# Step sizes from two float32r products instead of one float32 product, B and C turned by transposes, and weights awaited where they are first used

## The chip, the cores and the metric

The kernel runs on one core of a Trainium2 chip. The metric is the device time of one execution in microseconds (us), the median of three runs. TensorE is called PE, VectorE DVE, ScalarE ACT, GpSimd POOL, and SyncE, which only issues transfers here, SP.

## The reference, cut to what matters

```python
x = L0_attn_x                                  # (8, 2048, 512), float32
x = x + 0.5 * ffn(layernorm(x))                # FFN 1
x = x + attn(layernorm(x))                     # a state space layer
x = x + 0.5 * ffn(layernorm(x))                # FFN 2, same weights

def ffn(x):                                    # x_prev is x one token earlier, 0 at a sequence's start
    xr = mu_r * x + (1.0 - mu_r) * x_prev
    xk = mu_k * x + (1.0 - mu_k) * x_prev
    return sigmoid(xr @ W_r.T) * (square(relu(xk @ W_k.T)) @ W_v.T)

def attn(x):
    dt_r, Bm, C = split(x @ x_proj_w.T + x_proj_b, [64, 80])
    dt = softplus(dt_r @ dt_proj_w.T + dt_proj_b)        # the step sizes, (tokens, 512)
    A = -exp(A_log)                                      # (512, 16)
    # for each of 16 states n: h[t] = exp(dt*A[:,n])[t] * h[t-1] + (dt*x)[t] * Bm[t,n]
    return sum over n of h[t, :, n] * C[t, n]
```

## The kernel before, in words

The 16384 tokens are cut into 32 chunks of 512 tokens, four chunks to a sequence. The program is written out by hand as a software pipeline of rounds i = -1 to 34. A full round works on several chunks at once: FFN 1 and the projections of chunk i, the 16 states of the scan of chunk i-1, FFN 2 of chunk i-2, and the first layernorm of chunk i+1. A round has 64 phases, and each engine has its own list of work for each phase. One state n of the scan takes four phases, one for each group g of 128 channels.

What each engine does for the scan: ACT makes the decays `dec` (L496); POOL makes the driving terms `dbx`, one instruction a state (L451), two to three states ahead; DVE scans (L627), 64 times a round; PE turns the states by transposes into `h_tok` (L734), four to a turn; DVE multiplies two of a state's four token tiles by C and adds them to `xs` (L644); ACT multiplies the other two by C into a buffer `weighed` (L571), and POOL has a DMA add that buffer to `xs` (L461), one DMA a state. Each of these DMAs waits for the one before it to land. There are `W_DEEP` = 2 such buffers, so ACT waits, before it fills a buffer, for the DMA of two states earlier.

The other work is the table `ORDER` of pieces: K, R, V are the three products of an FFN (1 or 2), T and Z transposes of a normalized chunk, P the projection (96 outputs), C the turning of the B and C rows, D the step sizes. PE fills a bank of PSUM with a piece; the banks are a ring of four, freed in that order. `timetable` spreads the pieces over PE's phases by `PE_COST`, and then places ACT's, DVE's and POOL's parts at fixed distances (`LATER`, `LN_LATER`).

The places that matter below:
- **D.** ACT takes P's bank as `dt_r` (64 rows, L552) and `bc_t` (32 rows, L554). PE then turns `bc_t` by four small products with the identity (C, L776), and makes the four banks of D by one product each of `w_dt` and `dt_r` (L779); a 65th row of ones carries `dt_proj_b`. ACT copies each bank to `dt` (L559) and then runs one softplus over all four (L578), with a change of its table ahead of it and one behind it. Only then come `u` (POOL) and the next chunk's decays.
- **The statistics of the third layernorm** (kind 2, for FFN 2). DVE takes `bn_stats` of the four token tiles (L665). The third and the fourth wait until the last of the chunk's 16 DMAs has landed. The distance `LN_LATER` = 11 puts the first three into phase 11 of a round. POOL then makes scale and shift of them (L409 to L416), in its slot for state 5.
- **The ends of the second FFN.** DVE makes `gate` (L693), POOL adds it to `xs` (L423).
- **The start.** SP issues all weights, then the first two chunks of x; PE, ACT and POOL wait for all 11 weight transfers, and POOL scales `w_v` ahead of all other work.

Of the kernel before, what the change touches and what calls it, by code (L numbers as in the profile page):

```python
# [4 lines left out]

F32 = mybir.dt.float32
ALU = mybir.AluOpType
ACT = mybir.ActivationFunctionType

P = 128  # L10
T = 512
TT = T // P
# [9 lines left out]
DBX_DEEP = 3  # L22
W_DEEP = 2

PER_BATCH = 4
WEIGHTS_LOADED = 16 * 11
AHEAD = 1
# [4 lines left out]
LOAD_AT = 6  # L32
LN_LATER = 11
PHASES = 4 * N


def some(piece, lag, *ks):
# [34 lines left out]

LATER = dict(T=0, Z=1, K=1, R=1, V=0, P=1, C=0, D=1, mix=1)
SOFTPLUS_LATER = 1
# [31 lines left out]
def timetable():  # L106
# [102 lines left out]
def macaron_kernel(nc, x, ident, wr_t, wk_t, wv_t, mu_r, mu_k, xp_t, xp_b, dt_t, dt_b, a_log, scratch, out):  # L209
# [5 lines left out]
    with ExitStack() as ctx:  # L215
# [13 lines left out]
        w_x = sb("w_x", [P, DG, PROJ])  # L229
        w_dt = sb("w_dt", [RANK + 1, D])  # L230
        b_x = sb("b_x", [PROJ, 1])
# [16 lines left out]
        z_t = sb("z_t", [P, DG, T])  # L248
        dt_r = sb("dt_r", [RANK + 1, T])
# [3 lines left out]
        u = sb("u", [P, DG, T])  # L253
        b_all = sb("b_all", [P, 2, BG, T])
        dbx = sb("dbx", [P, DBX_DEEP, DG, T])
        h = sb("h", [P, H_DEEP, DG, T])
        weighed = sb("weighed", [P, W_DEEP, TT - 1, D])
        state = sb("state", [P, N, DG])
# [8 lines left out]
        h_tok = ps("h_tok", [P, 2, 512])  # L267

        weights_in = sem("weights_in")
        consts = sem("consts")  # L270
        a_exp = sem("a_exp")
# [13 lines left out]
        x_added = sem("x_added")  # L285
        dt_ready = sem("dt_ready")
        u_ready = sem("u_ready")
        dbx_ready = sem("dbx_ready")
# [49 lines left out]
        def _(sp):  # L338
            for dst, src in ((eye[:], ident), (mu[:, 0], mu_r), (mu[:, 1], mu_k), (b_x[:], xp_b),
                             (neg_a[:], a_log), (w_k[:], wk_t), (w_r[:], wr_t), (w_v[:], wv_t), (w_x[:], xp_t),  # L340
                             (w_dt[0:RANK, :], dt_t), (w_dt[RANK:RANK + 1, :], dt_b)):
                sp.dma_start(dst, src).then_inc(weights_in, 16)
# [6 lines left out]

            def dram_chunk(tensor, j):  # L350
                return tensor[j].rearrange("(t p) d -> p t d", p=P)

            def body(it):
                for group in range(2, N // BG):
                    if group == STORE_AT and it.has(3):
                        j = it.i - 3

                        sp.wait_ge(x_added, TT * (ffn_number(1, j) + 1))
                        sp.dma_start(dram_chunk(out, j), xs[:, j % RING]).then_inc(stored, 16)
                    if group == LOAD_AT and it.has(-1):  # L360
# [3 lines left out]
                        sp.dma_start(xs[:, j % RING], dram_chunk(x, j)).then_inc(x_in[j % RING], 16)  # L364
                    if it.has(1):

                        sp.wait_ge(dbx_ready, after(N * (it.i - 1) + BG * (group - 1)))
                        load_b(it.i - 1, group)
                if it.has(0):
                    j = it.i  # L370

                    sp.wait_ge(*read_through(it, j, "P", 0))
# [17 lines left out]
        def _(pool):  # L390
            pool.memset(zero[:], 0.0)
            pool.memset(eps[:], EPS)
            pool.memset(minus_half[:], -0.5)
            pool.memset(minus_one[:], -1.0)
            pool.memset(ones[:], 1.0)
            pool.memset(mixed[:, :, :, T:T + 1], 0.0)
            pool.wait_ge(weights_in, WEIGHTS_LOADED)
            pool.tensor_scalar(one_mu[:], mu[:], -1.0, 1.0, ALU.mult, ALU.add)
            pool.tensor_scalar(w_v[:], w_v[:], 0.25, None, ALU.mult).then_inc(consts, 1)
            pool.wait_ge(a_exp, 1)  # L400
            pool.tensor_scalar(neg_a[:], neg_a[:], -1.0, None, ALU.mult).then_inc(consts, 1)

# [50 lines left out]
            def accumulate(j, m):  # L453
# [5 lines left out]
                if k > 0:  # L459
                    pool.wait_ge(landed, 16 * k)  # L460
                pool.dma_start(xs[:, j % RING, first:TT], weighed[:, k % W_DEEP, first - 1:TT - 1],  # L461
                               accum_op=ALU.add).then_inc(landed, 16)

            def body(it):
                for slot in range(N):
# [8 lines left out]
                    if 0 <= j < chunks:  # L474
                        accumulate(j, m)
                if it.has(0):
                    driving_terms(it, it.i)
# [5 lines left out]
        def _(act):  # L483
            act.wait_ge(weights_in, WEIGHTS_LOADED)
            act.activation(neg_a[:], neg_a[:], ACT.Exp).then_inc(a_exp, 1)
            act.wait_ge(consts, 3)

# [25 lines left out]
            def read_bank(it, j, piece, k, step):  # L513
# [35 lines left out]
                elif what == "Z":  # L549
                    act.copy(z_t[:, k], src).then_inc(free, 1)  # L550
                elif what == "P" and step == 0:
                    act.activation(dt_r[0:RANK, :], src[0:RANK], ACT.Identity, bias=b_x[0:RANK])  # L552
                elif what == "P":
                    act.activation(bc_t[:], src[RANK:PROJ], ACT.Identity, bias=b_x[RANK:PROJ]).then_inc(free, 1)  # L554
                elif what == "C":
                    act.copy(bc_tok[:, j % 2], src[:, 0:TT * 2 * N].rearrange("p (t c) -> p t c", t=TT)).then_inc(
                        free, 1)
                elif what == "D":
                    act.copy(dt[:, j % 2, k], src).then_inc(free, 1)  # L559

            def weigh(it, j, unit):
# [7 lines left out]
                if k >= W_DEEP:  # L569
                    act.wait_ge(landed, 16 * (k - W_DEEP + 1))  # L570
                act.activation(weighed[:, k % W_DEEP, t - 1], h_tok[:, unit % 2], ACT.Copy,  # L571
                               scale=bc_tok[:, j % 2, t, N + m:N + m + 1]).then_inc(weighed_done, 1)
# [17 lines left out]
            def body(it):  # L590
                for phase in range(PHASES):
# [9 lines left out]
                    for piece, k, step, j in it.due(act_share[phase]):  # L601
# [4 lines left out]
                        else:  # L606
                            read_bank(it, j, piece, k, step)

            program(act, body)
# [3 lines left out]
        def _(dve):  # L613
            dve.memset(dt_r[RANK:RANK + 1, :], 1.0).then_inc(consts, 1)
            dve.wait_ge(consts, 3)

# [59 lines left out]
            def mix(it, j, piece, k, step):  # L676
# [19 lines left out]
            def body(it):  # L696
                for phase in range(PHASES):
# [8 lines left out]
                    for piece, k, step, j in it.due(dve_share[phase]):  # L706
                        if piece[0] == "S":
                            statistics(it, j, KIND[piece[1]], step)
                        if piece[0] == "T":
                            mix(it, j, piece, k, step)  # L710
                        if piece[0] == "V":
                            gate_value(it, j, piece[1], k)
# [5 lines left out]
        def _(pe):  # L718
            pe.wait_ge(weights_in, WEIGHTS_LOADED)
            pe.wait_ge(consts, 3)  # L720

# [28 lines left out]
            def fill_bank(it, j, piece, k, step):  # L750
                f, b = fills[j, piece, k], bank(j, piece, k)
                what, dst = piece[0], ring[:, bank(j, piece, k)]
                cols = slice(k * P, (k + 1) * P)
                if step == 0:

                    if (at := after(f // RING)) is not None:
# [11 lines left out]
                    if what == "C":  # L768

                        pe.wait_ge(*read_through(it, j, "P", 0))  # L770
# [65 lines left out]
```

## Time and profile before

| what | value |
|---|---|
| time of three runs | 4301.97 us median (4301.26 to 4302.2) |
| the profiled execution's own time | 4299.79 us |
| its span | 4298.0 us |
| granted TensorE clock, mean | 0.982 |
| busy share: PE, DVE, POOL, ACT | 95%, 89%, 81%, 76% |
| `u` of a chunk starts (POOL) | at 352.29 us, and 29 rounds later at 4081.66 us |

One round of the middle is thus 128.6 us. The busy shares count an engine as busy while any instruction is in it; PE's matmuls overlap, so its share says little about how much room there is. What decides is which engine waits for which at which place of a round.

### The profile page before, as it was taken

How to read it: one execution, taken by the hardware profiler on the slowest of the kernel's cores; microseconds unless marked ns; L12 is line 12 of the kernel's file. 1: busy time of each engine (PE TensorE's matmuls, PEld its weight loads, DVE VectorE, ACT ScalarE, POOL GpSimd, SP SyncE). 2: the span in 40 equal slices, each digit the busy share in tenths (PEclk: the TensorE clock that was granted, in tenths of full speed). 3: DMA queues.
4: the chain of work that ended last, by engine and by line, in shares of the span. 5: the costliest groups of instructions: out<-in, count | busy, mean ns of one | idle time of the engine just before them, and what ended most of it. 6: DMA issues, size and time to landing. Idle time of an engine off the chain costs nothing.

```text
span 4298.0 us, 52335 instructions
## 1 busy us (share of the span) xinstructions
PE 4082.0 (95%) x16640; PEld 2271.8 (53%) x16640; DVE 3844.0 (89%) x4705; ACT 3246.1 (76%) x5314; POOL 3482.6 (81%) x2314
## 2 busy tenths in 40 slices
PE   5789999999999999999999999999999999999976
PEld 2455555555555555555555555555555555555543
DVE  1889999999999999999999999999999999999993
ACT  2777778777788777878777878777878777878762
POOL 1878888888888888888888888888888888888882
PEclk8899999999999999999999999999999999999978
DMA  1445545555445554544545544545444555544552
GB/s 58 101 103 116 118 97 120 125 116 116 117 104 115 123 115 116 121 105 109 123 118 117 120 106 108 123 115 120 116 110 104 123 119 116 117 116 99 115 116 49
DMA packets 183892, 477.80 MB, mean 111 GB/s; under 512 B 18561, under 2 KB 18817, under 8 KB 183234
## 3 DMA queue, kind: packets, MB, share of 16 engines
q0 software_dynamic: 73728, 268.47, 32.9%
q1 hardware_dynamic: 109890, 205.99, 15.1%
q8 instruction: 134, 2.20, 0.2%
q14 instruction: 140, 1.15, 0.1%
HBM read 171.35 MB, written 34.60 MB: 48 GB/s over the span
## 4 chain that ended last, share of the span: by engine, by line
PE 41%; DVE 26%; issue 10%; DMA 10%; POOL 6%; ACT 6%; DVEq 0%; SPq 0%; POOLq 0%; ACTq 0%
PE ring L782 28%; DVE h L627 12%; DMA xs<-weighed 10%; PE h_tok L734 9%; DVE mixed L681 6%; DVE xs L644 5%; POOL dbx L451 3%; PE ring L779 3%; POOL xs L423 2%; DVE stats L665 2%; ACT xn L587 2%; DVE gate L693 1%; ACT dec L496 1%; ACT weighed L571 1%; PE ring L776 1%
## 5 line engine op out<-in xcount | busy, mean ns | idle before, releaser
L451 POOL TENSOR_TENSOR dbx<-u,b_all 128x2048 f32<-128x2048 f32 x512 | 2436.9, 4760 | 1.0 <-DMA b_all<-scratch_b 0.9
L627 DVE TENSOR_TENSOR_SCAN h<-dec,state,dbx 128x512 f32<-128x512 f32 x1536 | 1908.4, 1267 | 106.3 <-ACT dec L496 95.4
L496 ACT ACTIVATE dec<-dt,neg_a 128x512 f32<-128x512 f32 x2048 | 1410.3, 692 | 586.5 <-DVE h L627 580.2
L734 PEld LDWEIGHTS h_tok<-eye,h 128*128 128x128 f32 x8192 | 1010.5, 142 | 1109.3 <-issue 805.4
L734 PE MATMUL h_tok<-eye,h 128*128 128x128 f32 x8192 | 1255.2, 277 | 79.6 <-ACT weighed L571 40.9
L782 PE MATMUL ring<-mixed,w_k 128*128 128x512 f32 x2048 | 1001.0, 600 | 29.8 <-DVE mixed L681 29.8
L782 PE MATMUL ring<-w_r,mixed 128*128 128x512 f32 x2048 | 1000.3, 594 | 15.8 <-ACT z_t L550 15.8
L782 PE MATMUL ring<-w_v,key 128*128 128x512 f32 x2048 | 982.0, 595 | 10.2 <-DVE gate L693 10.0
L571 ACT ACTIVATE weighed<-h_tok,bc_tok 128x512 f32<-128x512 f32 x1024 | 695.5, 679 | 281.3 <-DMA xs<-weighed 181.7
L644 DVE SCALAR_TENSOR_TENSOR xs<-h_tok,bc_tok,xs 128x512 f32<-128x512 f32 x1024 | 744.5, 727 | 85.9 <-PE h_tok L734 83.7
L423 POOL TENSOR_TENSOR xs<-xs,gate 128x512 f32<-128x512 f32 x256 | 351.2, 1374 | 402.5 <-DVE gate L693 402.2
L627 DVE TENSOR_TENSOR_SCAN h<-dec,dbx 128x512 f32<-128x512 f32 x512 | 605.0, 1207 | 47.9 <-ACT dec L496 44.3
L461 POOL DMA_DIRECT2D xs<-weighed x512 | 490.9, 959 | 184.8 <-DMA xs<-weighed 127.7
L782 PEld LDWEIGHTS ring<-w_v,key 128*128 128x128 f32 x2048 | 345.4, 190 | 242.4 <-issue 223.3
L782 PEld LDWEIGHTS ring<-mixed,w_k 128*128 128x128 f32 x2048 | 341.8, 192 | 245.4 <-issue 245.2
L782 PEld LDWEIGHTS ring<-w_r,mixed 128*128 128x128 f32 x2048 | 340.5, 190 | 216.2 <-issue 193.3
L681 DVE SCALAR_TENSOR_TENSOR mixed<-ring,mu,mixed 128x512 f32<-128x512 f32 x512 | 356.0, 738 | 40.9 <-ACT mixed L534 40.8
L534 ACT ACTIVATE mixed<-ring,one_mu 128x512 f32<-128x512 f32 x512 | 321.6, 697 | 28.2 <-PE ring L773 26.2
L587 ACT ACTIVATE xn<-xs,shift,rstd 128x512 f32<-128x512 f32 x384 | 299.0, 805 | 36.3 <-POOL shift L416 36.3
L437 POOL TENSOR_TENSOR state<-h,ones 128x4 f32<-128x4 f32 x509 | 227.0, 446 | 109.1 <-DVE h L627 107.0
L665 DVE BATCH_NORM_STATS2 stats<-xs 128x6 f32<-128x512 f32 x384 | 249.0, 678 | 55.9 <-DMA xs<-weighed 35.0
L773 PE MATMUL ring<-eye,xn 128*128 128x128 f32 x1536 | 219.7, 282 | 70.4 <-ACT xn L587 51.5
(45 smaller groups left out, 1966.6 us busy)
## 6 DMA issues: line engine op xcount, KB each, us to landing
xs<-weighed POOLq DMA_DIRECT2D x512, 512.0 KB, 5.0
b_all<-scratch_b SPq DMA_DIRECT2D x512, 256.0 KB, 3.3
xs<-in_x SPq DMA_DIRECT2D x32, 1024.0 KB, 5.7
out_y<-xs SPq DMA_DIRECT2D x32, 1024.0 KB, 5.7
w_k<-in_wk_t SPq DMA_DIRECT2D x1, 1024.0 KB
w_r<-in_wr_t SPq DMA_DIRECT2D x1, 1024.0 KB
w_v<-in_wv_t SPq DMA_DIRECT2D x1, 1024.0 KB
scratch_b<-bc_t SPq DMA_DIRECT2D x64, 16.0 KB
```

The source lines that it names most:

```text
L423: pool.tensor_tensor(xs[:, j % RING, t], xs[:, j % RING, t], gate[:, t], ALU.add).then_inc(x_added, 1)
L451: pool.tensor_tensor(dbx[:, (N * j + n) % DBX_DEEP], u[:], b_n, ALU.mult).then_inc(dbx_ready, 1)
L461: pool.dma_start(xs[:, j % RING, first:TT], weighed[:, k % W_DEEP, first - 1:TT - 1], accum_op=ALU.add).then_inc(landed, 16)
L496: act.activation(dec[:, unit % 2], dt[:, j % 2, g], ACT.Exp, scale=neg_a[:, g, n:n + 1]).then_inc(dec_ready, 1)
L571: act.activation(weighed[:, k % W_DEEP, t - 1], h_tok[:, unit % 2], ACT.Copy, scale=bc_tok[:, j % 2, t, N + m:N + m + 1]).then_inc(weighed ...
L587: act.activation(xn[:, t], xs[:, j % RING, t], ACT.Identity, scale=rstd[:, kind, t:t + 1], bias=shift[:, kind, t:t + 1]).then_inc(normed[k ...
L627: dve.tensor_tensor_scan(h[:, (N * j + n) % H_DEEP, g], dec[:, unit % 2], dbx[:, (N * j + n) % DBX_DEEP, g], 0.0 if j % PER_BATCH == 0 els ...
L644: dve.scalar_tensor_tensor(out=xs[:, j % RING, t], in0=h_tok[:, unit % 2], scalar=bc_tok[:, j % 2, t, N + m:N + m + 1], in1=xs[:, j % RING ...
L665: dve.bn_stats(stats[:, kind, step], xs[:, j % RING, step]).then_inc(bn_done[kind], 1)
L681: ins = dve.scalar_tensor_tensor(out=dst, in0=ring[:, b], scalar=mu[:, step, k:k + 1], in1=dst, op0=ALU.mult, op1=ALU.add)
L734: ins = pe.transpose(h_tok[:, unit % 2, g * P:(g + 1) * P], h[:, (N * j + m) % H_DEEP, g, t * P:(t + 1) * P], eye[:])
L782: ins = pe.matmul(dst[0:PROJ] if what == "P" else dst, stationary, moving, start=(step == 0), stop=(step == PE_STEPS[what] - 1))
```

## The change

- **D:** `dt_r` has 128 rows now. ACT writes the upper 64 (rounded to float32r), and a new DVE instruction (`low_half`) writes what rounding cut off into the lower 64. The weights are split likewise once, at the start, into `w_dt_high` and `w_dt_low`, with `dt_proj_w` on both halves of the partitions. Each bank of D is the sum of two float32r products. The row of ones is gone; ACT adds the bias while it takes the bank (an ACTIVATE with a bias per partition instead of a COPY).
- **C:** four `transpose` instead of four products with the identity.
- **Waits:** C waits for a new semaphore `projected`; D waits for the lower half.
- **Buffers:** `W_DEEP` 3 instead of 2, of two token tiles each instead of three.
- **Order:** R1's third piece stands behind V1's first one; `LN_LATER` is 10 instead of 11.
- **Start:** the first chunk of x is loaded ahead of the weights; PE waits for each weight where it first uses it; POOL and ACT prepare weights behind the first layernorm.

```diff
-W_DEEP = 2
+W_DEEP = 3
...
-LN_LATER = 11
+LN_LATER = 10
...
-         + some("R1", 0, 0, 1, 2)
+         + some("R1", 0, 0, 1)
          + some("V1", 0, 0)
-         + some("R1", 0, 3)
+         + some("R1", 0, 2, 3)
...
+        if p == "P":
+            read_at[p, k] = place(dve, read_at[p, k] + LATER["low"], p, k, 0)
...
+            load_x(0)
+            for dst, src in ((eye[:], ident), (mu[:, 0], mu_r), (mu[:, 1], mu_k)):
+                sp.dma_start(dst, src).then_inc(first_in, 16)
+            sp.dma_start(w_k[:], wk_t).then_inc(w_k_in, 16)
+            sp.dma_start(w_r[:], wr_t).then_inc(w_r_in, 16)
...
+            def prepare_weights():
+                pool.wait_ge(weights_in, WEIGHTS_LOADED)
+                pool.tensor_scalar(w_v[:], w_v[:], 0.25, None, ALU.mult).then_inc(consts, 1)
+                pool.wait_ge(w_dt_rounded, 1)
+                pool.tensor_tensor(w_dt_low[:].bitcast(F32R), w_dt_raw, w_dt_high[:], ALU.subtract).then_inc(consts, 1)
...
-                    act.activation(dt_r[0:RANK, :], src[0:RANK], ACT.Identity, bias=b_x[0:RANK])
+                    act.activation(dt_r[0:RANK, :].bitcast(F32R), src[0:RANK], ACT.Identity, bias=b_x[0:RANK])
...
-                    act.copy(dt[:, j % 2, k], src).then_inc(free, 1)
+                    act.activation(dt[:, j % 2, k], src, ACT.Identity, bias=b_dt[:, k:k + 1]).then_inc(free, 1)
...
+            def low_half(it, j):
+
+                b = bank(j, "P", 0)
+                dve.wait_ge(projected, j + 1)
+                dve.scalar_tensor_tensor(out=dt_r[RANK:P, :].bitcast(F32R), in0=ring[0:RANK, b], scalar=b_x[0:RANK],
+                                         in1=dt_r[0:RANK, :], op0=ALU.add, op1=ALU.subtract).then_inc(done[b], 1)
...
-            pe.wait_ge(weights_in, WEIGHTS_LOADED)
-            pe.wait_ge(consts, 3)
+            pe.wait_ge(first_in, FIRST_LOADED)
...
-                        ins = pe.matmul(dst[:, t * 2 * N:(t + 1) * 2 * N], bc_t[:, t * P:(t + 1) * P],
-                                        eye[0:2 * N, 0:2 * N], start=True, stop=True)
+                        ins = pe.transpose(dst[:, t * 2 * N:(t + 1) * 2 * N], bc_t[:, t * P:(t + 1) * P],
+                                           eye[0:2 * N, 0:2 * N])
...
-                    ins = pe.matmul(dst, w_dt[:, cols], dt_r[:], start=True, stop=True)
+                    moving = dt_r[:].bitcast(F32R)
+                    pe.matmul(dst, w_dt_high[:, cols].bitcast(F32R), moving, start=True, stop=False)
+                    ins = pe.matmul(dst, w_dt_low[:, cols].bitcast(F32R), moving, start=False, stop=True)
```

What this moves, engine by engine. First DVE, phases 8 to 13 of a round, where the statistics of the third layernorm stand (`h` is a scan, `xs` a sum, `stats` the statistics). Before:

```order
L627 SCALAR_TENSOR_TENSOR h<-dec,state,dbx 128x512 x2
L644 SCALAR_TENSOR_TENSOR xs<-h_tok,bc_tok,xs 128x512
L627 SCALAR_TENSOR_TENSOR h<-dec,state,dbx 128x512
L665 BN_STATS stats<-xs 128x6 x3
L627 SCALAR_TENSOR_TENSOR h<-dec,state,dbx 128x512
L644 SCALAR_TENSOR_TENSOR xs<-h_tok,bc_tok,xs 128x512
L665 BN_STATS stats<-xs 128x6
L672 MEMSET spare 128x1
L674 BN_AGGR mean_var<-stats 128x2 x4
```

And in the changed kernel (its own line numbers), the same place:

```order
L663 SCALAR_TENSOR_TENSOR h<-dec,state,dbx 128x512 x2
L680 SCALAR_TENSOR_TENSOR xs<-h_tok,bc_tok,xs 128x512
L701 BN_STATS stats<-xs 128x6 x3
L663 SCALAR_TENSOR_TENSOR h<-dec,state,dbx 128x512
L701 BN_STATS stats<-xs 128x6
L708 MEMSET spare 128x1
L710 BN_AGGR mean_var<-stats 128x2 x4
```

One scan (state 2, group 3) stood ahead of the three statistics and stands behind them now; the fourth and the aggregation stand ahead of the next scan and sum. POOL's scale and shift move with them, from its slot for state 5 to that for state 4, ahead of one `weighed` DMA and one `dbx`.

PE at C and D (phases 50 to 53). Before:

```order
L776 MATMUL ring<-eye,bc_t 128x32 x4
L734 MATMUL h_tok<-eye,h 128x128 x4
L779 MATMUL ring<-dt_r,w_dt 128x512 x2
L734 MATMUL h_tok<-eye,h 128x128 x4
L779 MATMUL ring<-dt_r,w_dt 128x512 x2
L734 MATMUL h_tok<-eye,h 128x128 x4
```

And in the changed kernel, the first half of it:

```order
L830 MATMUL ring<-eye,bc_t 128x32 x4
L778 MATMUL h_tok<-eye,h 128x128 x4
L834 MATMUL ring<-dt_r,w_dt_high 128x512
L835 MATMUL ring<-dt_r,w_dt_low 128x512
L834 MATMUL ring<-dt_r,w_dt_high 128x512
L835 MATMUL ring<-dt_r,w_dt_low 128x512
```

Each product has become two; nothing else moves there. On DVE the new instruction stands alone behind the scan of phase 49:

```order
L663 SCALAR_TENSOR_TENSOR h<-dec,state,dbx 128x512
L726 SCALAR_TENSOR_TENSOR dt_r<-ring,b_x,dt_r 64x512
L663 SCALAR_TENSOR_TENSOR h<-dec,state,dbx 128x512
L680 SCALAR_TENSOR_TENSOR xs<-h_tok,bc_tok,xs 128x512
L663 SCALAR_TENSOR_TENSOR h<-dec,state,dbx 128x512 x2
```

The instructions around it are those of before.

## Rows read from the trace of the kernel before

**Rows 1.** The page, part 4: chain that ended last, by engine

```profile
PE 41%; DVE 26%; issue 10%; DMA 10%; POOL 6%; ACT 6%; DVEq 0%; SPq 0%; POOLq 0%; ACTq 0%
```

**Rows 2.** The chain in order of time, one round: start us, us, what

```profile
2044.46 1.27 POOL xs L423
...
2050.92 6.19 DMA xs<-weighed
...
2057.64 8.01 DMA xs<-weighed
```

**Rows 3.** Timeline of DVE, same round: start us, us, what, count, [idle before <-releaser]

```profile
2065.68 0.69 DVE L665 BATCH_NORM_STATS2 stats<-xs 128x6 f32<-128x512 f32 x1 [1.20 <-DMA xs<-weighed]
...
2069.23 2.43 DVE L627 TENSOR_TENSOR_SCAN h<-dec,state,dbx 128x512 f32<-128x512 f32 x2
```

**Rows 4.** Waits between 352 and 4081 us: total us, times, longest us

```profile
DVE stats L665 <- DMA xs<-weighed: 20.5, 22, 1.6
...
ACT bc_tok L556 <- PE ring L776: 11.2, 23, 1.9
...
DVE gate L693 <- PE ring L782: 5.9, 11, 1.1
```

**Rows 5.** The chain in order of time at C and D, one round earlier

```profile
2011.65 1.00 PE ring L776 x8
...
2013.24 1.72 PE ring L779 x4
```

**Rows 6.** Timeline of ACT at C and D, to the first decay behind the softplus

```profile
2141.61 0.27 ACT L556 COPY bc_tok<-ring 128x128 f32<-128x128 f32 x1 [0.43 <-PE ring L776]
...
2144.06 1.08 ACT L559 COPY dt<-ring 128x512 f32<-128x512 f32 x2
...
2146.46 0.69 ACT L571 ACTIVATE weighed<-h_tok,bc_tok 128x512 f32<-128x512 f32 x1 [0.72 <-PE h_tok L734]
...
2148.73 1.28 ACT L578 ACT_TABLE_LOAD   x1
...
2153.25 0.69 ACT L496 ACTIVATE dec<-dt,neg_a 128x512 f32<-128x512 f32 x1
```

**Rows 7.** Timeline of DVE at C and D

```profile
2139.92 1.28 DVE L627 TENSOR_TENSOR_SCAN h<-dec,state,dbx 128x512 f32<-128x512 f32 x1 [0.70 <-ACT dec L496]
...
2149.48 0.75 DVE L644 SCALAR_TENSOR_TENSOR xs<-h_tok,bc_tok,xs 128x512 f32<-128x512 f32 x1 [2.06 <-PE h_tok L734]
...
2154.07 1.28 DVE L627 TENSOR_TENSOR_SCAN h<-dec,state,dbx 128x512 f32<-128x512 f32 x1 [1.86 <-ACT dec L496]
```

**Rows 8.** Groups of instructions: count | busy us, mean ns of one | idle before

```profile
L414 POOL TENSOR_TENSOR rstd<-rstd,minus_half 128x4 f32<-128x4 f32 x96 | 99.2, 1033 | 7.5
...
L559 ACT COPY dt<-ring 128x512 f32<-128x512 f32 x128 | 69.0, 595 | 2.7 <-PE ring L779 2.7
...
L552 ACT ACTIVATE dt_r<-ring,b_x 64x512 f32<-64x512 f32 x32 | 21.7, 678 | 3.2 <-PE ring L782 3.2
```

**Rows 9.** Timeline of all engines, 0 to 40 us

```profile
0.73 0.40 SPq L342 DMA_DIRECT2D eye<-in_ident  x1
...
20.67 2.47 DVE L665 BATCH_NORM_STATS2 stats<-xs 128x6 f32<-128x512 f32 x4 [19.30 <-POOL neg_a L401]
...
36.96 3.75 PE L782 MATMUL ring<-mixed,w_k 128*128 128x512 f32 x4 [4.75 <-DVE mixed L681]
```

**Rows 10.** DMA issues: KB each, median us from issue to landing

```profile
xs<-weighed POOLq DMA_DIRECT2D x512, 512.0 KB, 5.0
...
xs<-in_x SPq DMA_DIRECT2D x32, 1024.0 KB, 5.7
```

**Rows 11.** The chain in order of time, round 0

```profile
101.91 4.75 PE ring L779 x8
```

**Rows 12.** Timeline of POOL, the same round as rows 2

```profile
2066.94 0.89 POOL L461 DMA_DIRECT2D xs<-weighed  x1 [3.70 <-ACT weighed L571]
...
2096.89 1.27 POOL L423 TENSOR_TENSOR xs<-xs,gate 128x512 f32<-128x512 f32 x1 [2.99 <-DVE gate L693]
```

More of the change, by code:

```diff
@@ L6 @@
 F32 = mybir.dt.float32
+F32R = mybir.dt.float32r
 ALU = mybir.AluOpType
@@ L22 @@
 DBX_DEEP = 3
-W_DEEP = 2
+W_DEEP = 3
 PER_BATCH = 4
-WEIGHTS_LOADED = 16 * 11
+FIRST_LOADED = 16 * 3
+WEIGHTS_LOADED = 16 * (6 + DG)
 AHEAD = 1
@@ L248, in macaron_kernel @@
         z_t = sb("z_t", [P, DG, T])
-        dt_r = sb("dt_r", [RANK + 1, T])
+        dt_r = sb("dt_r", [P, T])
         bc_t = sb("bc_t", [2 * N, T])
@@ L256, in macaron_kernel @@
         h = sb("h", [P, H_DEEP, DG, T])
-        weighed = sb("weighed", [P, W_DEEP, TT - 1, D])
+        weighed = sb("weighed", [P, W_DEEP, TT - 2, D])
         state = sb("state", [P, N, DG])
@@ L267, in macaron_kernel @@
         h_tok = ps("h_tok", [P, 2, 512])
+        first_in = sem("first_in")
+        w_k_in = sem("w_k_in")
+        w_r_in = sem("w_r_in")
         weights_in = sem("weights_in")
+        constants = sem("constants")
+        one_mu_ready = sem("one_mu_ready")
         consts = sem("consts")
@@ L359, in body @@
                         sp.dma_start(dram_chunk(out, j), xs[:, j % RING]).then_inc(stored, 16)
-                    if group == LOAD_AT and it.has(-1):
+                    if group == LOAD_AT and it.has(-1) and it.i >= 0:
                         j = it.i + 1
@@ L390, in _ @@
         def _(pool):
[L391 to L401, printed above, removed]
+            pool.memset(zero[:], 0.0).then_inc(constants, 1)
+            pool.memset(eps[:], EPS).then_inc(constants, 1)
+            pool.memset(minus_half[:], -0.5).then_inc(constants, 1)
+            pool.memset(minus_one[:], -1.0).then_inc(constants, 1)
+            pool.memset(ones[:], 1.0).then_inc(constants, 1)
+            pool.memset(mixed[:, :, :, T:T + 1], 0.0).then_inc(constants, 1)
+            pool.wait_ge(constants, 6)
+            pool.wait_ge(first_in, FIRST_LOADED)
+            pool.tensor_scalar(one_mu[:], mu[:], -1.0, 1.0, ALU.mult, ALU.add).then_inc(one_mu_ready, 1)
+            def prepare_weights():
[3 more added lines that the diff above has]
+                pool.tensor_tensor(w_dt_low[:].bitcast(F32R), w_dt_raw, w_dt_high[:], ALU.subtract).then_inc(consts, 1)
+                pool.wait_ge(a_exp, 1)
+                pool.tensor_scalar(neg_a[:], neg_a[:], -1.0, None, ALU.mult).then_inc(consts, 1)
             def scale_and_shift(it, j, kind):
@@ L460, in accumulate @@
                     pool.wait_ge(landed, 16 * k)
-                pool.dma_start(xs[:, j % RING, first:TT], weighed[:, k % W_DEEP, first - 1:TT - 1],
+                pool.dma_start(xs[:, j % RING, first:TT], weighed[:, k % W_DEEP, first - 2:TT - 2],
                                accum_op=ALU.add).then_inc(landed, 16)
@@ L475, in body @@
                         accumulate(j, m)
+                if it.i == -1:
+                    prepare_weights()
                 if it.has(0):
@@ L483, in _, with prepare_decays @@
         def _(act):
-            act.wait_ge(weights_in, WEIGHTS_LOADED)
-            act.activation(neg_a[:], neg_a[:], ACT.Exp).then_inc(a_exp, 1)
-            act.wait_ge(consts, 3)
+            act.wait_ge(one_mu_ready, 1)
+            def prepare_decays():
+                act.wait_ge(weights_in, WEIGHTS_LOADED)
+                act.copy(w_dt_high[:].bitcast(F32R), w_dt_raw).then_inc(w_dt_rounded, 1)
+                act.activation(neg_a[:], neg_a[:], ACT.Exp).then_inc(a_exp, 1)
+                act.wait_ge(consts, 3)
             def decay(it, j, unit):
@@ L551, in read_bank @@
                 elif what == "P" and step == 0:
-                    act.activation(dt_r[0:RANK, :], src[0:RANK], ACT.Identity, bias=b_x[0:RANK])
+                    act.activation(dt_r[0:RANK, :].bitcast(F32R), src[0:RANK], ACT.Identity, bias=b_x[0:RANK])
                 elif what == "P":
-                    act.activation(bc_t[:], src[RANK:PROJ], ACT.Identity, bias=b_x[RANK:PROJ]).then_inc(free, 1)
+                    act.activation(bc_t[:], src[RANK:PROJ], ACT.Identity, bias=b_x[RANK:PROJ]).then_inc(
+                        projected, 1)
                 elif what == "C":
@@ L570, in weigh @@
                     act.wait_ge(landed, 16 * (k - W_DEEP + 1))
-                act.activation(weighed[:, k % W_DEEP, t - 1], h_tok[:, unit % 2], ACT.Copy,
+                act.activation(weighed[:, k % W_DEEP, t - 2], h_tok[:, unit % 2], ACT.Copy,
                                scale=bc_tok[:, j % 2, t, N + m:N + m + 1]).then_inc(weighed_done, 1)
@@ L613, in _ @@
         def _(dve):
-            dve.memset(dt_r[RANK:RANK + 1, :], 1.0).then_inc(consts, 1)
-            dve.wait_ge(consts, 3)
+            dve.wait_ge(first_in, FIRST_LOADED)
             def scan(it, j, n, g):
@@ L710, in body @@
                             mix(it, j, piece, k, step)
+                        if piece == "P":
+                            low_half(it, j)
                         if piece[0] == "V":
@@ L754, in fill_bank @@
                 if step == 0:
+                    if (j, k) == (0, 0) and what == "K":
+                        pe.wait_ge(w_k_in, 16)
+                    if (j, k) == (0, 0) and what == "R":
+                        pe.wait_ge(w_r_in, 16)
+                    if (j, k) == (0, 0) and what == "V":
+                        pe.wait_ge(weights_in, WEIGHTS_LOADED)
+                        pe.wait_ge(consts, 3)
                     if (at := after(f // RING)) is not None:
@@ L768, in fill_bank @@
                     if what == "C":
+                        pe.wait_ge(projected, j + 1)
+                    if what == "D" and k == 0:
                         pe.wait_ge(*read_through(it, j, "P", 0))
```

27 lines of the change are left out of this document (18 added, 9 removed).

## The prediction

> **What bounds the kernel now.** I read the chain that ended last first, since the busy shares name no winner: PE holds 41% of it, DVE 26%, transfers 10% [rows 1]. So no engine is the bound all round; the bound changes hands within a round of 128.6 us. Then I followed the chain through one round, and each engine's timeline where it changes hands. Four stretches matter.
>
> First, the turn of the round. DVE's last gates release POOL's last add at 2044.46; POOL then issues the last `weighed` DMAs of a chunk one after another, and the last two take 6.19 and 8.01 us to land [rows 2]. DVE has to wait for the last landing ahead of its third statistic and stands idle for 1.20 us until 2065.68 [rows 3]. This is no accident of one round: it happens 22 times in 29 rounds, 20.5 us in total [rows 4]. Behind the landing DVE works without a pause until K2 can start. So whatever stands behind that landing on DVE counts in full.
>
> Second, from K2 to Z PE is dense and paces DVE; the change has nothing there.
>
> Third, C and D. PE's stretch is dense: eight short instructions for C in 1.00 us, and four for D in 1.72 us, then four more behind a turn; a product of D is two instructions, each 0.43 us behind the one before [rows 5]. ACT waits for it twice, 0.43 us ahead of `bc_tok` and 0.72 us ahead of a `weighed`, and then goes without a pause through the copies to the softplus (its table change begins at 2148.73) and the first decay behind it at 2153.25 [rows 6]. DVE waits for both: 2.06 us for a turn of PE's, then 1.86 us for that decay [rows 7]. The reader should see that these two waits stand in a row: take the first away and DVE merely arrives earlier at the second. The end of this stretch is ACT's decay at 2153.25, not PE.
>
> Fourth, the start: nothing useful runs until DVE's first statistics at 20.67, and the first product of K1 starts at 36.96 [rows 9].
>
> **The change part by part.** The sum is made against the profiled execution's own 4299.79 us, 2.2 us under the median of the three runs.
>
> D and C on PE. Today's D is four products of two instructions each, 8 x 0.43 = 3.44 us a round [rows 5]. The new D is eight products. No product of one pass stands in the trace, so I bound it: it can take as long as one of today's instructions (0.43 us, no gain), or half of it if today's instruction holds two passes (0.215 us, gain 1.72 us a round). A loss, should each product be two instructions again, would be 3.44 us; the description speaks against it. I take 0.215. C's eight instructions, 1.00 us for all, become four transposes: gain 0.5. PE thus gains 2.2 us a round.
> The Trainium skill bears on the price of a pass: "FP8 and Floating Point Precision", section TensorE Precision Notes, states that true FP32 takes four passes through the array, so by it one pass is a quarter of 0.86 us, 0.215 us (an estimate from that page); no run shown here has a single pass.
>
> What ACT gets of it. Its waits for PE were 0.39 us ahead of `bc_tok` (11.2 us over 29 rounds [rows 4]) and 0.72 us ahead of `weighed` [rows 6]; both go, since PE is 0.5 and then 1.4 us and more ahead of them. Against this, four takings of a bank now add a bias. The nearest rows: a copy of a bank takes 595 ns, the ACTIVATE with a bias that fills `dt_r` 678 ns [rows 8], so 83 ns more each; at worst nothing of it overlaps the next instruction, which would make 678 against the 0.48 us at which two copies follow each other [rows 6], 0.2 us each. I take 83 ns, 0.33 us in all. The first decay behind the softplus comes 0.39 + 0.72 - 0.33 = 0.78 us earlier. That is what a round gains here, not 2.2.
>
> `low_half` on DVE: one 64x512 instruction of about 0.7 us (as the sums, 0.75 [rows 7]). It stands behind the scan of phase 49, where DVE waits 0.70 us for ACT's decay anyway [rows 7], and PE reaches D only behind C, which ended for ACT at 2141.61 [rows 6], so the half would be done 1 us and more ahead of D even with C half as long. I take 0; if that cover were gone, 0.7.
>
> The third statistics, one phase earlier. The last landing hangs on POOL's adds and the two DMAs, and none of it moves. A third `weighed` buffer lets ACT run ahead, and DVE then arrives at its wait earlier, but the landing is the same. Behind the landing there is now one scan more, 1.2 us (two take 2.43 [rows 3]). In the 7 rounds in which DVE did not wait it costs a little less; I take 1.15 us a round. From below: 0, if the landing came 1.2 us earlier. From above: a whole phase of the round, 128.6 / 64 = 2.0 us.
>
> V1's first piece ahead of R1's third: the wait of `gate` for PE, 5.9 us over 29 rounds [rows 4], 0.2 us a round, goes.
>
> The third buffer itself: ACT's waits for a landing go, but all they delayed was DVE ahead of its own wait for the landing. I count 0.
>
> The start. The first load is issued at 0.73 [rows 9] and takes 5.7 us to land [rows 10]; so the first statistics start near 6.4 instead of 20.67, and all up to K1 follows as before: 14.3 us gained. The weights' preparation moves behind the first layernorm on POOL and ACT, and lies beside the mixing of the first chunk and K1's first products; with weights and vector work as before it ends before ACT takes K1's first bank, and if it did not, the start would give back what it is late. In round 0 nothing covers D: the chain holds 4.75 us of D [rows 11] and then the last copy; with faster products ACT's four takings set the pace, and I take 2.5 us off.
>
> Sum over 31 rounds with D beside a scan, and 31 with the third statistics beside one: 31 x (1.15 - 0.2 - 0.78) = +5.3 us. With -14.3 and -2.5 it is -11.5: 4288.3 for a profiled execution, 4290 for the median.
>
> **The rivals.**
> *A. The landing comes earlier, so the statistics cost nothing.* For it: the DMAs take 6.19 and 8.01 us here [rows 2], against 5.0 in the median of all 512 [rows 10], so a small shift of a store or a load could shorten them. Against: POOL's program ahead of them is unchanged. The time: 31 x 1.15 = 36 less, 4254.
> *B. PE is the bound after all and gives all of its gain:* 31 x 2.2 = 68 instead of the round's +5, 4217. Against it stand DVE's two waits in a row [rows 7].
> *C. POOL is held by the earlier statistics (slower).* Place: POOL's slot for state 4. Its scale and shift now stand ahead of the next `weighed` DMA, which went out at 2066.94 [rows 12]. The statistics would end at 2065.68 + 0.7 for the third, 1.2 for the scan and 1.2 for the rest = 2068.8; the longest of the four small instructions takes 1033 ns [rows 8], and I put all four at 2 us, so the DMA and all behind it are 3.9 us later. It decides as soon as POOL's lag is more than the idle time it meets later, 2.99 us ahead of the third add of FFN 1 [rows 12]: the second layernorm then starts 0.9 us later, 31 x 0.9 = 28 us: 4318. If the lag meets no idle time at all, far more.
> *D. The products in float32r bring nothing.* ACT then keeps some 0.45 us of its wait: 31 x 0.45 = 14, 4304.
>
> **How the numbers follow.** My forecast 0.40, A 0.20, B 0.05, C 0.25, D 0.10. Less than about 0.2% (8.6 us) can't be told from no change with this kernel, so faster means below 4293.4, slower above 4310.6. The forecast's own range is 4275 to 4312 (bias 0.2 instead of 0.083 us a taking: +15; `low_half` uncovered: up to +20; the landing's price 0.8 or 1.3): faster 0.22, same 0.16, slower 0.02. A and B are faster, C slower, D mostly same (0.08). In all: faster 0.47, same 0.24, slower 0.29. The range leaves out B and C's far end: 4250 to 4325.
>
> **What would show it.** Right: K1's first product near 22.7 us; DVE's wait for the landing grown from 0.7 to about 3 us a round and everything behind it a scan later; DVE's wait for PE at C and D gone and its wait for the decay behind the softplus grown to over 3 us; PE idle more than before, although it has less to do; rounds of the middle within 0.5 us of 128.6. Wrong: a last landing less than 20 us behind POOL's last add (A), DVE without a wait behind the softplus (B), POOL's second and third adds of FFN 1 late by over 3 us and Z's statistics waiting (C), D's products 0.43 us apart (D).

## The result, and the profile after

| kernel | median us | lowest to highest | runs |
|---|---|---|---|
| before | 4300.77 | 4294.83 to 4305.37 | 9 |
| changed | 4315.01 | 4310.71 to 4325.44 | 9 |

The changed kernel takes 1.0035 times as long (95% interval 1.0024 to 1.0045): 14 us slower. The forecast was 11.5 us faster. The profiled execution took 4313.82 us, at a mean granted TensorE clock of 0.980 (0.982 before). That mean hides something, which is told behind experiment 5.

Where did it go? POOL's start of `u` cuts the program into rounds:

| stretch (from one start of `u` to the next) | before us | after us | difference |
|---|---|---|---|
| to the first | 110.65 | 94.59 | -16.1 |
| first to second, second to third | 241.65 | 236.36 | -5.3 |
| 29 rounds, each | 128.60 | 129.74 | 29 x 1.14 = +33.1 |
| from the last to the end | 216.3 | 218.5 | +2.2 |

That adds up to the 14 us. The start gave nearly what was forecast. The second row was not forecast, and part of it can be the clock: in the first of these two rounds it was granted at its lower level (1.2 GHz) for 38.0 us before and for 34.1 us after. A round of the middle, forecast 0.17 us longer, became 1.14 us longer. A round cut at the starts of named scans on DVE (mean of 27 rounds of the middle) says where:

| phases of the round | before us | after us |
|---|---|---|
| 0 to 28 | 54.84 | 56.77 |
| 48 to 50 (`low_half`) | 3.81 | 3.91 |
| 50 to 56 (C, D, softplus) | 14.18 | 13.28 |

All other stretches are equal within 0.1 us. C and D gained 0.90 us; the turn of the round lost 1.93. The chain on the profile's page moved with it, off PE and onto ACT, POOL and the transfers (compare [rows 1]):

```profile
PE 25%; DVE 23%; ACT 15%; DMA 13%; POOL 13%; issue 12%; DVEq 0%; POOLq 0%; ACTq 0%; SPq 0%
```

First the turn of the round. The chain in order of time, which answers to [rows 2] (start us, us, what):

```profile
2046.01 6.39 DMA xs<-weighed
...
2052.93 7.56 DMA xs<-weighed
2060.51 0.69 DVE stats L701
2061.21 1.18 DVE h L663
```

The last two transfers take about what they took before, and the third statistic still starts as the last one lands. The timeline of DVE behind that landing, which answers to [rows 3]:

```profile
2060.51 0.69 DVE L701 BATCH_NORM_STATS2 stats<-xs 128x6 f32<-128x512 f32 x1 [2.62 <-DMA xs<-weighed]
2061.13 1.27 DVE L663 TENSOR_TENSOR_SCAN h<-dec,state,dbx 128x512 f32<-128x512 f32 x1
2062.31 0.67 DVE L701 BATCH_NORM_STATS2 stats<-xs 128x6 f32<-128x512 f32 x1
...
2063.11 0.38 DVE L710 BATCH_NORM_AGGREGATE mean_var<-stats 128x2 f32<-128x6 f32 x4
2063.41 1.27 DVE L663 TENSOR_TENSOR_SCAN h<-dec,state,dbx 128x512 f32<-128x512 f32 x1
2064.59 0.73 DVE L680 SCALAR_TENSOR_TENSOR xs<-h_tok,bc_tok,xs 128x512 f32<-128x512 f32 x1
```

The wait for the landing has grown to 2.62 us here; about 3 us was forecast. But look at the last line, the sum (L680). It starts 4.08 us behind the landing (2064.59 - 2060.51). Before, one scan stood between the third statistic and that sum, and it started 1.8 us behind. The sum reads `h_tok`, and with it PE gets a bank back. So the timeline of PE in the same stretch:

```profile
2061.36 1.88 PE L838 MATMUL ring<-w_r,mixed 128*128 128x512 f32 x4
2065.47 0.63 PE L778 MATMUL h_tok<-eye,h 128*128 128x128 f32 x4 [2.22 <-DVE xs L680]
```

PE, which was dense here, stands idle for 2.22 us, waiting for the bank. That is no accident of one round; the waits of the 29 rounds (331 to 4093 us; us in total, times, longest):

```profile
DVE stats L701 <- DMA xs<-weighed: 79.5, 29, 3.6
PE h_tok L778 <- DVE xs L680: 67.9, 30, 3.2
...
DVE gate L736 <- PE ring L838: 6.3, 7, 1.0
```

Before, the second line was this:

```profile
PE h_tok L734 <- DVE xs L644: 1.5, 4, 0.4
```

The third line of the changed kernel shows that the wait of `gate` did not go (5.9 us before, [rows 4]).

Then C and D. The timeline of PE, which answers to [rows 5]:

```profile
2138.00 0.43 PE L830 MATMUL ring<-eye,bc_t 32*128 32x32 f32 x4
...
2138.77 0.48 PE L834 MATMUL ring<-dt_r,w_dt_high 128*128 128x512 f32 x1
2139.09 0.39 PE L835 MATMUL ring<-dt_r,w_dt_low 128*128 128x512 f32 x1
2139.32 0.39 PE L834 MATMUL ring<-dt_r,w_dt_high 128*128 128x512 f32 x1
2139.55 0.39 PE L835 MATMUL ring<-dt_r,w_dt_low 128*128 128x512 f32 x1
...
2140.74 0.50 PE L834 MATMUL ring<-dt_r,w_dt_high 128*128 128x512 f32 x1 [0.37 <-ACT gate L582]
```

Read the starts, not the lengths: once under way, float32r products start 0.23 us apart, where an instruction of before took 0.43. The last line shows the next limit: D's third bank waits until ACT's `gate` has freed it. From the first transpose of C to the turn behind D, PE takes 3.73 us instead of 5.37 (mean of 27 rounds). ACT and DVE at the same place, which answer to [rows 6] and [rows 7]:

```profile
2138.66 0.27 ACT L591 COPY bc_tok<-ring 128x128 f32<-128x128 f32 x1
...
2141.37 1.25 ACT L594 ACTIVATE dt<-ring,b_dt 128x512 f32<-128x512 f32 x2
...
2143.12 0.68 ACT L606 ACTIVATE weighed<-h_tok,bc_tok 128x512 f32<-128x512 f32 x1
```

```profile
2136.81 0.74 DVE L726 SCALAR_TENSOR_TENSOR dt_r<-ring,b_x,dt_r 64x512 fp32r<-64x512 f32 x1
...
2145.42 0.75 DVE L680 SCALAR_TENSOR_TENSOR xs<-h_tok,bc_tok,xs 128x512 f32<-128x512 f32 x1 [0.53 <-PE h_tok L778]
...
2150.90 1.28 DVE L663 TENSOR_TENSOR_SCAN h<-dec,state,dbx 128x512 f32<-128x512 f32 x1 [2.74 <-ACT dec L530]
```

ACT's two waits for PE are gone. DVE's first wait fell from 2.06 to 0.53 us and its second grew from 1.86 to 2.74. Of two waits in a row the second takes up much of what the first gives: PE is done 1.64 us earlier, and the stretch is 0.90 us shorter.

Last the start, which answers to [rows 9]; the timeline of all engines:

```profile
7.17 2.47 DVE L701 BATCH_NORM_STATS2 stats<-xs 128x6 f32<-128x512 f32 x4 [7.17 <-DMA mu<-in_mu_k]
...
11.96 1.28 ACT L622 ACT_TABLE_LOAD   x1 [11.96 <-POOL shift L444]
...
24.73 5.89 PE L838 MATMUL ring<-mixed,w_k 128*128 128x512 f32 x7 [4.76 <-DVE mixed L717]
```

The statistics start 13.5 us earlier, K1's first product 12.2 us earlier: the table load of ACT, 1.28 us, now stands on the path between them. The statistics wait for the transfer of `mu`, not for x alone.

### The profile page after: what moved, and what is told of

It is laid out like the page before. It is cut to its first block, busy times and chain, and to the rows that moved or that the text cites. A ratio compares the mean times of both kernels' runs of the same rounds, so it can differ in the third digit from the quotient of the medians.

```text
span 4312.0 us, 52152 instructions
## 1 busy us (share of the span) xinstructions
PE 4021.0 (93%) x16512; PEld 2261.1 (52%) x16512; DVE 3868.5 (90%) x4736; ACT 3266.7 (76%) x5315; POOL 3482.4 (81%) x2315
## 3 DMA queue, kind: packets, MB, share of 16 engines
q14 instruction: 140, 1.15, 0.1%
## 4 chain that ended last, share of the span: by engine, by line
PE 25%; DVE 23%; ACT 15%; DMA 13%; POOL 13%; issue 12%; DVEq 0%; POOLq 0%; ACTq 0%; SPq 0%
PE ring L838 18%; DMA xs<-weighed 13%; DVE h L663 9%; POOL dbx L479 7%; PE h_tok L778 6%; DVE mixed L717 5%; DVE xs L680 4%; ACT dec L530 3%; POOL xs L451 3%; ACT xn L622 3%; ACT weighed L606 3%; DVE stats L701 3%; POOL xs L489 2%; ACT dt L613 1%; DVE gate L736 1%
## 5 line engine op out<-in xcount | busy, mean ns | idle before, releaser
L680 DVE SCALAR_TENSOR_TENSOR xs<-h_tok,bc_tok,xs 128x512 f32<-128x512 f32 x1024 | 747.9, 730 | 43.6 <-PE h_tok L778 43.2
L451 POOL TENSOR_TENSOR xs<-xs,gate 128x512 f32<-128x512 f32 x256 | 361.4, 1413 | 325.8 <-DVE gate L736 325.6
L489 POOL DMA_DIRECT2D xs<-weighed x512 | 500.8, 978 | 124.8 <-DMA xs<-weighed 73.7
```

The lines of the kernel that those rows point to most:

```text
L451: pool.tensor_tensor(xs[:, j % RING, t], xs[:, j % RING, t], gate[:, t], ALU.add).then_inc(x_added, 1)
L680: dve.scalar_tensor_tensor(out=xs[:, j % RING, t], in0=h_tok[:, unit % 2], scalar=bc_tok[:, j % 2, t, N + m:N + m + 1], in1=xs[:, j % RING ...
```

## The experiments

Theory: behind the landing DVE works in its written order, so each instruction that stands there ahead of the sum of phase 12 delays that sum, PE's bank and the round by its own length. The rivals are those of the prediction: POOL held in slot 4 (C), products that bring nothing (D), or that the D and C part itself costs more than it gives.

**1. The statistics back in phase 11.**

```diff
-LN_LATER = 10
+LN_LATER = 11
```

> The changed kernel with LN_LATER back at 11; nothing else undone. Theory (the statistics one phase earlier cost the rounds 1.9 us each, all else together gains): the stretch from a round's start to phase 28 falls from 56.8 us back to about 54.8, a round to 127.8, and the time to 4315 - 31 x 1.9 = 4256, faster than both kernels. Rival (the loss comes from the work that was added to ACT and DVE, the bias and the lower half): the time stays within 10 us of 4315.

Measured: 4250.84 us, ratio to before 0.9888 (0.9873 to 0.9903); a round 127.63 us. So the place of the statistics costs the changed kernel 64 us, 2.11 us a round, and everything else together gains 50. Waits of the 29 rounds:

```profile
DVE stats L701 <- DMA xs<-weighed: 46.4, 29, 2.5
...
PE h_tok L778 <- DVE xs L680: 19.9, 41, 1.8
```

**2. The statistics in phase 10, in the kernel before.**

```diff
-LN_LATER = 11
+LN_LATER = 10
```

> The kernel before with LN_LATER 10 and nothing else. Theory: the statistics alone cost it about what they cost the changed kernel, 31 x 1.9 = 59 us: 4360, 10 us more or less. Rival (they cost only in company of the third buffer, which lets DVE arrive at its wait earlier): under 20 us, 4320 or less.

Measured: 4382.58 us, ratio 1.0194 (1.0179 to 1.021), and a round of 131.33. The direction holds, but it costs 82 us here, not 59, and more than in the changed kernel. Something besides the order costs; experiment 4 splits it.

**3. The changed kernel with POOL's scale and shift back in slot 5 (rival C).**

```diff
-        at = give_pool(at, "N" + kind, 0) + 2
+        at = give_pool(at + (kind == "2"), "N" + kind, 0) + 2
```

> The changed kernel with DVE's order as it is (three statistics in phase 10, the rest in phase 11), but POOL's scale and shift back in its slot for state 5 and ACT's normalizing with it in phases 17 and 18. Theory (the price is paid on DVE and PE, behind the landing): no gain, within 10 us of 4315. Rival (POOL held in its slot for state 4, rival C of the prediction): the loss of 1.9 us a round goes, about 4256.

Measured: 4314.79 us, ratio 1.004 (1.0028 to 1.0053), the changed kernel's own time. POOL does stand and wait in slot 4; the waits of the changed kernel, and then of this one:

```profile
POOL rstd L437 <- DVE mean_var L710: 190.2, 57, 6.2
```

```profile
DVE stats L701 <- DMA xs<-weighed: 76.5, 29, 3.4
PE h_tok L778 <- DVE xs L680: 64.9, 30, 3.0
...
POOL rstd L437 <- DVE mean_var L710: 45.9, 28, 2.0
```

Taking 144 us of POOL's waiting for the statistics away changes nothing, while PE's 65 us stay: rival C is out for this kernel.

**4. Experiment 2 with slot 5.** The edits of 2 and 3 together, in the kernel before.

```diff
-LN_LATER = 11
+LN_LATER = 10
...
-        at = give_pool(at, "N" + kind, 0) + 2
+        at = give_pool(at + (kind == "2"), "N" + kind, 0) + 2
```

> The kernel before with DVE's statistics in phases 10 and 11, but POOL's scale and shift left in its slot for state 5. Theory: with two buffers POOL's slot does cost, since the weighed DMA behind it comes late and ACT waits for its landing; without that, only DVE's order is left, 2.1 us a round as in the changed kernel: 4301 + 31 x 2.1 = 4366, some 16 under the 4383 with the slot for state 4. Rival (two buffers make the order itself dearer): 4383.

Measured: 4346.21 us, ratio 1.0106 (1.0089 to 1.0123). That is neither 4366 nor 4383: with two buffers slot 4 costs 36 us and the order 46. What slot 4 costs shows where ACT waits for the DMA that frees a buffer; experiment 2, then this one:

```profile
ACT weighed L571 <- DMA xs<-weighed: 213.9, 130, 4.0
...
DVE h L627 <- ACT dec L496: 179.6, 185, 2.4
```

```profile
ACT weighed L571 <- DMA xs<-weighed: 155.6, 77, 3.7
...
DVE h L627 <- ACT dec L496: 130.4, 129, 2.1
```

With POOL's work in slot 4, ACT waits 58 us longer for its buffer, and DVE 49 us longer for decays. Rival C is thus a real mechanism in the kernel before, and another edit of the change covers it. The third buffer is the likely one, since ACT's wait for these DMAs is 18.7 us in the changed kernel; no run takes that buffer alone away and leaves slot 4.

**5. Half of the move.** In the changed kernel the first three statistics stay in phase 10, the fourth and the aggregation go to phase 12, behind the sum.

```diff
         for s in range(TT + 1):
...
+            if kind == "2" and s == TT - 1:
+                at = 2 * PHASES + LN_LATER + 2
```

> The changed kernel with the first three statistics in phase 10 as there, but the fourth and the aggregation behind the scan and the sum of phase 12, as before the change; POOL's scale and shift go to the slot for state 5 with them. Theory (of the 1.9 us a round, about 1.1 is the scan that stands behind the landing, and about 0.9 comes from the sum of phase 12, which stands 1.2 us later behind the fourth statistic and the aggregation and keeps PE waiting for its bank): half of the loss goes, 4315 - 31 x 0.9 = 4287. Rival (only POOL's slot matters): about 4256.

Measured: 4286.74 us, ratio 0.9968 (0.9955 to 0.9981), a round of 128.68: half way between the changed kernel and experiment 1. Waits:

```profile
DVE stats L703 <- DMA xs<-weighed: 77.3, 29, 3.5
...
PE h_tok L780 <- DVE xs L682: 42.9, 59, 2.0
```

The wait for the landing is that of the changed kernel; only PE's wait has shrunk. Five kernels, side by side (sum behind landing and PE idle: mean of 27 rounds of the middle; PE's idle time ahead of the turns of these phases):

| kernel | sum behind landing us | PE idle, phase 14, us | PE idle, phases 13 to 17, us | round us |
|---|---|---|---|---|
| experiment 1 | 1.80 | 0.17 | 0.50 | 127.63 |
| experiment 5 | 2.96 | 1.14 | 1.48 | 128.68 |
| changed | 4.08 | 2.33 | 2.33 | 129.74 |
| before | 1.87 | 0.00 | 0.34 | 128.60 |
| experiment 4 | 4.10 | 1.47 | 1.68 | 130.03 |

From experiment 1 to 5 the sum comes 1.16 us later, PE is idle for 0.98 us more, and the round is 1.05 us longer. From there to the changed kernel it is 1.12, 0.85 and 1.06 us. This is the cause, shown: the late sum costs what it keeps PE waiting. The kernel before says so too. In experiment 4 the sum comes 2.23 us later than before, as late as in the changed kernel, but PE is idle for only 1.34 us more, and the round is 1.43 us longer.

The second step holds a part that is not the order. In 7 of the changed kernel's 29 rounds the granted clock falls to its lower level, 1.2 GHz, for 3.4 us. Each fall begins within 0.6 us of the end of PE's idle stretch at phase 14. That stretch lasts 2.1 to 3.1 us in these 7 rounds and 2.0 to 3.2 in the others, so its length alone does not tell which round has a fall. Experiments 1 and 5 and the kernel before show no such fall in their 29 rounds. Against the same rounds of experiment 1, these 7 rounds are 3.15 us longer and the other 22 are 1.78 us longer. By these numbers I put the clock at 0.3 us of the 2.11 us a round, an estimate; no run holds the clock and changes the order alone.

**6. The third buffer alone, in the kernel before.**

```diff
-W_DEEP = 2
+W_DEEP = 3
...
-        weighed = sb("weighed", [P, W_DEEP, TT - 1, D])
+        weighed = sb("weighed", [P, W_DEEP, TT - 2, D])
...
```

> The kernel before with three weighed buffers and nothing else. Theory (DVE waits for the last landing anyway, so what the buffers spare it ahead of that wait is spent at the wait): no change, within 8 us of 4301, with DVE's waits for the decays in phases 5 and 9 gone (1.2 us a round) and its wait in phase 11 longer by as much. Rival (the waits of ACT for a landing are worth what DVE waits for them): 31 x 1.2 = 37 us less, 4264.

Measured: 4294.1 us, ratio 0.9983 (0.9974 to 0.9992): 7 us gained. The waits of the kernel before, and then of this one:

```profile
ACT weighed L571 <- DMA xs<-weighed: 160.5, 82, 3.5
```

```profile
ACT weighed L571 <- DMA xs<-weighed: 10.7, 13, 0.8
...
DVE stats L665 <- DMA xs<-weighed: 48.0, 29, 2.5
```

ACT's waits have nearly gone, and DVE waits for the landing longer, 48.0 us instead of 20.5 [rows 4]: most of the gain is spent there, because the landing has not moved (21.25 us behind the first scan of the round, 21.14 before).

**7. The D and C part and the start alone.** The changed kernel with `LN_LATER` 11, two buffers and the order of before.

```diff
-W_DEEP = 3
+W_DEEP = 2
...
-LN_LATER = 10
+LN_LATER = 11
...
-         + some("R1", 0, 0, 1)
+         + some("R1", 0, 0, 1, 2)
          + some("V1", 0, 0)
-         + some("R1", 0, 2, 3)
+         + some("R1", 0, 3)
...
```

> The changed kernel with LN_LATER 11, two weighed buffers and the old order of R1 and V1; what is left of the change is D, C and the start. Theory: the start gives 16 us (first driving terms at 94.6 instead of 110.6), D and C 0.8 us a round as in the changed kernel: 4301 - 16 - 25 = 4260, 6 more or less. Rival (what PE is spared, 2.2 us a round, comes through): 4301 - 16 - 68 = 4217.

Measured: 4254.23 us, ratio 0.9895 (0.9881 to 0.9908), 48 us gained: the start's 16, 5 in the first two rounds, and 0.85 us in each of the 29 rounds of the middle. Rival B would have given 68 us in the rounds alone; it is out. Against experiment 1 the third buffer and V1's place together are worth 3 us, which the intervals of the two do not tell from nothing.

**8. D's banks taken by a copy**, otherwise as experiment 1. The kernel leaves out the bias of the step sizes, so its output is not the layer's.

```diff
-LN_LATER = 10
+LN_LATER = 11
...
-                    act.activation(dt[:, j % 2, k], src, ACT.Identity, bias=b_dt[:, k:k + 1]).then_inc(free, 1)
+                    act.copy(dt[:, j % 2, k], src).then_inc(free, 1)
```

> The changed kernel with LN_LATER 11, and ACT takes the four banks of D by a copy as before the change: the bias of the step sizes is left out. Theory (behind D the round hangs on ACT, so each taking's 0.1 us counts four times a round): 31 x 0.41 = 13 us less than the 4251 with the bias, 4238. Rival (PE or DVE sets the pace there): 4251, no change.

Measured: 4238.91 us, ratio 0.9858 (0.9845 to 0.9871), 12 us under experiment 1, which is 0.096 us for each of 31 x 4 takings. The group of the taking, in the changed kernel and here (mean ns of one behind the busy time):

```profile
L594 ACT ACTIVATE dt<-ring,b_dt 128x512 f32<-128x512 f32 x128 | 80.7, 684 | 1.2 <-PE ring L835 1.1
```

```profile
L594 ACT COPY dt<-ring 128x512 f32<-128x512 f32 x128 | 68.7, 592 | 1.7 <-PE ring L835 1.7
```

The bias costs 92 ns an instruction, and all of it reaches the end of the kernel: phases 50 to 56 shrink from 13.28 to 12.93 us, 0.35 us for four takings of 0.092. The Trainium skill, "ScalarE: Activation LUTs", section What ACT_TABLE_LOAD costs, states that each operand that points to one value per partition adds about 93 ns to an ACTIVATE; the trace agrees.

**9. The statistics a phase later than before**, in the changed kernel.

```diff
-LN_LATER = 10
+LN_LATER = 12
```

> The changed kernel with LN_LATER 12, one phase later than before the change. With 11 DVE still waits 1.62 us a round for the last landing. Theory: one more scan and one more sum ahead of the wait (1.8 us) cover it, a round loses about 1.6 us more, 4251 - 31 x 1.6 = 4201. Rival (POOL's scale and shift, ACT's normalizing and the transposes behind it are then late for the products of K2, which takes the gain back): 4235 or more.

Measured: 4228.85 us, ratio 0.9833 (0.9818 to 0.9848), a round of 126.77. Faster, but between the two times expected: it gave 0.86 us a round and not 1.6.

```profile
DVE xs L680 <- PE h_tok L778: 40.6, 97, 1.1
...
DVE stats L701 <- DMA xs<-weighed: 1.1, 1, 1.1
```

The landing wait is gone, as expected. DVE now waits more for PE's turns (the first line; 29.2 us in 67 times in experiment 1), which is 0.4 us a round. Its waits for decays (107.1 instead of 101.6 us), for driving terms and for POOL's adds grew by another 0.3. Together that is the 0.7 us a round that is missing; it is read from the waits, not tested.

**10. Still a phase later.**

```diff
-LN_LATER = 10
+LN_LATER = 13
```

> The changed kernel with LN_LATER 13. With 12 DVE's wait for the landing is gone, so nothing more is to be had: within 6 us of 4229. Rival (the time goes on falling with the distance, as from 10 to 11 and from 11 to 12): 4210 or less.

Measured: 4224.69 us, ratio 0.9823 (0.9809 to 0.9838). With no wait left at the landing the place no longer matters: a round takes 126.78 us, as in experiment 9 (126.77). This is the best version that was run, 76 us under the kernel before.

## Why the prediction was wrong

**The step that failed** is "The third statistics, one phase earlier". It reads: "Behind the landing there is now one scan more, 1.2 us", and takes 1.15 us a round. It measures 2.11 (experiment 1 against the changed kernel), just beyond the upper bound of 2.0. For the scan alone the term was right: experiment 5 gives 1.05 us for it. What was left out of the sum is the other half of the same move: the fourth statistic and the aggregation came one phase forward too, ahead of the sum of phase 12. The rows of the order showed this, but the working counted only the scan. So the other 1.06 us of the 2.11 stood in no term: some 0.8 us is that later sum, and some 0.3 us is the clock that falls behind PE's longer idle stretch (both estimates, from the rounds with and without a fall).

The premise was too simple as well. It says that whatever stands behind the landing on DVE counts in full. What counts is how long the first instruction that another engine waits for, here that sum with PE's bank, keeps this engine idle: 2.23 us on DVE cost 1.43 us a round in experiment 4. And the range of the forecast took 0.8 to 1.3 us for this term, not the working's own bounds of 0 and 2.0. The missing 0.96 us a round is 30 us over 31 rounds; with it the sum of -11.5 is +18, where +14 was measured.

**Right, by its own steps:**
- *The round without the statistics.* Forecast -0.78 for C and D and -0.2 for `gate`; measured 128.60 to 127.63, -0.97 in all. That the totals agree is in part luck, since the shares differ: the stretch of C and D gave 0.90, `low_half` took 0.1, and the third buffer, put at 0, gave about 0.1 (experiment 6). V1's place did take the wait of `gate` away once the statistics were back (1.0 us in experiment 1, 6.3 in experiment 7), but no time shows for it.
- *A single-pass product.* 0.215 us was taken; the starts are 0.23 apart. The estimate from "FP8 and Floating Point Precision" in the Trainium skill (section TensorE Precision Notes) holds within 7%. Rival D is out. PE as a whole was spared 1.64 us a round, not 2.2: the first of each four products is followed only after 0.31 to 0.34 us, and the third bank waits.
- *ACT's bias.* 0.083 us a taking was taken, 0.096 measured (experiment 8).
- *`low_half`.* 0.74 us, and the 0.70 us wait in front of the next scan covers nearly all of it: its stretch is 0.1 us longer.
- *The start.* -16.8 was forecast up to the first `u`, -16.1 measured, but by luck in part. K1's first product came 12.2 us earlier, not 14.3; not counted were the wait for `mu` and the table load, 1.28 us. C, D and softplus of round 0 gave 1.8 us, not 2.5. Another 1.8 us is the clock: the products of P in round 0 took 5.43 us before, at a mean granted clock of 0.67, and 3.66 us after, at 1.00, the higher level of 2.4 GHz.

**The rivals.** A is out: the last transfer lands 21.20 us behind the first scan of the round, 21.14 before (mean of 27 rounds). B is out by experiment 7 and by DVE's wait for the decay, which grew (to 2.71 us in the mean of 27 rounds; over 3 was forecast). C forecast 4318, near what was measured, for a reason that experiment 3 excludes.

**What stays open.** The order costs 46 us with two buffers (experiment 4) and 64 in the changed kernel. PE's idle time and the clock's falls (one in experiment 4, in 29 rounds) account for the difference to about 0.1 us a round, but why PE comes later to that turn with two buffers was not tested. Nor was what takes half of the gain in experiment 9, nor whether the clock would stay up if PE were given work in its idle stretch.

## What to carry to other kernels

When instructions move across a wait on an engine that works in order, write out the whole list between that wait and the first instruction that frees something for another engine, before and after the move, and price that difference, not only the instruction that the move is named after. Then look how long the other engine stands idle for it, and what its clock does there. Where waits stand in a row, a faster product is worth what the next engine can take of it (0.9 of the 1.6 us that PE was spared here). And an edit that costs nothing measurable in one kernel can cost 36 us in another (POOL's slot 4 here): test edits together as well as one by one.

## What the runs showed of the hardware that was not expected

- float32r products of 128x512 start 0.23 us apart on PE where each instruction of a float32 product took 0.43 us, so a float32 product, two instructions, takes nearly four times as long. The prediction took 0.215 for it and could not know. In round 0 of the changed kernel, from 88.0 to 90.2 us, the mean granted clock was 0.52, close to its lower level of 1.2 GHz, and there the float32r products started 0.43 us apart.
- The granted clock fell for 3.4 us in 7 of 29 rounds of the changed kernel, each time within 0.6 us of the end of an idle stretch of PE of 2.1 to 3.1 us. Experiment 3, with 2.24 us of idle time in the mean, shows such falls in 7 rounds too, experiment 4, with 1.47 us at phase 14, in one, and experiment 5, with 1.14 us, in none.
- With faster products two banks of D go through before the next limit: the third waits 0.37 us until ACT's `gate` has freed it (PE's rows above). That ACT sets the pace of this stretch is shown by experiment 8.
